# Extra matmuls on constant data in the lookups of a graph network's setup

**Profiler page.** One profiled execution on the slowest core, in us unless ns is written; L12 is line 12 of the kernel. 1 busy time (PEld: TensorE's weight loads), 2 busy tenths in 40 slices (PEclk: granted clock), 3 DMA queues, 4 the chain that ended last, 5 costly groups with the idle time before them and its releaser, 6 DMA issues.

```text
span 1742.1 us, 29285 instructions
## 1 busy us (share of the span) xinstructions
PE 1185.8 (68%) x6235; PEld 912.3 (52%) x6235; DVE 879.5 (50%) x2152; ACT 534.5 (31%) x853; POOL 836.1 (48%) x1023
## 2 busy tenths in 40 slices
PE   7665387596695785776876697579966669995000
PEld 7443133565664665556656565566655656663000
DVE  6434576354363362453563265325633225665886
ACT  4232220232332232223322232233322333332345
POOL 1543201444454355355455365445644545655885
PEclk9655568788797797888897898789988899998555
DMA  0930001513414325225125313541244448444898
GB/s 22 376 102 2 2 1 48 152 55 121 138 61 145 103 78 162 74 103 156 62 93 160 103 67 117 152 124 60 78 131 147 134 137 301 147 171 159 272 335 303
DMA packets 98038, 224.52 MB, mean 129 GB/s; under 512 B 14496, under 2 KB 14496, under 8 KB 97968
## 3 DMA queue, kind: packets, MB, share of 16 engines
q0 software_dynamic: 34432, 104.72, 20.6%
q1 hardware_dynamic: 57200, 107.52, 17.3%
q10 hardware_dynamic: 6336, 11.54, 1.7%
HBM read 137.91 MB, written 85.82 MB: 128 GB/s over the span
## 4 chain that ended last, share of the span: by engine, by line
PE 60%; issue 11%; DMA 9%; DVE 7%; POOL 4%; ACT 3%; another core or an unknown queue 2%; ACTq 1%; DVEq 1%; POOLq 0%; SPq 0%
PE ps_a L1199 19%; PE ps_y L1219 11%; PE ps_y L1220 9%; PE ps_y L1224 9%; DMA rows<-h_rows,slot 5%; PE ps_y L1215 4%; POOL rows L507 3%; DMA rows<-h_rows,idx_f 3%; PE ps_a L1114 2%; DVE agg_t L606 1%; PE ps_a L1180 1%; ACT agg_t L957 1%; PE ps_z L1086 1%; PE ps_a L1182 1%
## 5 line engine op out<-in xcount | busy, mean ns | idle before, releaser
L1199 PE MATMUL ps_a<-sel,rows 128*128 128x128 f32 x2560 | 410.7, 327 | 281.7 <-DVE sel L788 118.9
L1199 PEld LDWEIGHTS ps_a<-sel,rows 128*128 128x128 f32 x2560 | 383.2, 237 | 310.9 <-issue 310.4
L456 POOL DMA_INDIRECT rows<-h_rows,slot x290 | 278.8, 962 | 272.4 <-issue 133.4
L464 POOL TENSOR_TENSOR s_lo<-agg_t,s_hi 128x512 fp32r<-128x512 f32 x168 | 216.7, 1291 | 307.3 <-ACT s_hi L999 307.3
L994 ACT ACTIVATE agg_t<-ps_a 128x508 f32 x320 | 190.4, 595 | 529.7 <-PE ps_a L1199 297.5
L788 DVE TENSOR_SCALAR sel<-iota,by_tile 128x128 f32<-128x128 f32 x344 | 124.9, 367 | 402.1 <-PE ps_a L1199 215.6
L1219 PE MATMUL ps_y<-w_hi,s_hi 128*128 128x512 f32 x672 | 288.5, 429 | 9.0 <-ACT s_hi L999 9.0
L1220 PE MATMUL ps_y<-w_lo,s_hi 128*128 128x512 f32 x672 | 270.6, 403 | 0.0
L861 DVE BATCH_NORM_STATS2 small<-ps_y 128x6 f32<-128x512 f32 x168 | 117.5, 699 | 170.0 <-PE ps_y L1224 168.9
L1224 PE MATMUL ps_y<-w_hi,s_lo 128*128 128x512 f32 x672 | 184.5, 397 | 0.0
L1219 PEld LDWEIGHTS ps_y<-w_hi,s_hi 128*128 128x128 f32 x672 | 129.5, 193 | 74.3 <-issue 51.5
(11 more groups left out here) (209 smaller groups left out, 1263.4 us busy)
## 6 DMA issues: line engine op xcount, KB each, us to landing
h_rows<-rows SPq DMA_DIRECT2D x124, 256.0 KB, 2.0
h_rows<-agg_t SPq DMA_DIRECT2D x1, 20480.0 KB
out<-agg_t SPq DMA_DIRECT2D x78, 256.0 KB
agg_t<-in_x SPq DMA_DIRECT2D x19, 1024.0 KB, 6.2
h_rows<-rows ACTq DMA_DIRECT2D x44, 256.0 KB, 3.3
w_raw<-in_Ws SPq DMA_DIRECT2D x32, 256.0 KB
rows<-h_rows,slot POOLq DMA_INDIRECT x290
rows<-in_ln_g SPq DMA_DIRECT2D x8, 256.0 KB, 3.7
```

What stands on the lines that cost most here:

```text
L456: g.indirect_dma_start(out=rows[:, k, :], out_offset=None, in_=table[:, :], in_offset=bass.IndirectOffsetOnAxis(ap=slot[:, k:k + 1], axis=0))\
L464: g.tensor_tensor(s_lo[:, k, :, :], agg_t[:, :, bass.ds(c * P, P)], s_hi[:, k, :, :].bitcast(f32), ALU.subtract).then_inc(lo_ok, 1)
L1199: m = mm(ps_a[k % GS][:, b, :], rows[:, k, b * P:(b + 1) * P], sel[:, k % GS, :], start=True, stop=True)
```

**Timings so far.**

| what | us |
|---|---|
| median of 3 runs | 1740.03 |
| the runs | 1739.23, 1740.03, 1748.45 |
| profiled execution, its own time | 1743.88 |
| profiled execution, span | 1742.1 |
| TensorE busy, over the span | 1185.8 (68%) |
| VectorE busy | 879.5 (50%) |
| ScalarE busy | 534.5 (31%) |
| GpSimd busy | 836.1 (48%) |

**Reference program.**

```python
deg_out = clip(segment_sum(ones, src), 1); deg_in = clip(segment_sum(ones, dst), 1)
for W, b, g, beta in layers:            # 8 layers, 512 features
    h = h * rsqrt(deg_out)
    agg = segment_sum(h[src], dst) * rsqrt(deg_in)
    h = gelu(layer_norm(agg @ W + b, g, beta))
return layer_norm(x + h)
```

**Change tried.** Matmuls of 128 x 512 on constant data are added. Each multiplies a matrix of ones by 512 columns of one of the turned one-hot tables and writes the bank `ps_z`, which the turned sources, or nothing, overwrite later; no result is read. Two go ahead of each `turn_src` in the first three lookups, four in the fourth lookup, and five behind each chunk of the last two lookups: 60 + 40 + 100 = 200 in all.

```diff
+            def fill(n, some):
+
+                for _ in range(n):
+                    mm(ps_z[:, :], ones_b, some[:, 0:D], start=True, stop=True)
+
             def turn_src(m_no):
 
                 hot, rows_n = ((src_hi, NR), (src_lo, P))[m_no % 2]
                 if m_no > 0:
                     pe.wait_ge(sturned, m_no)
+                fill(2 if m_no < LEVELS * CH else 4, dst_lo_t)
                 for j in range(KB):
                     m = mm(ps_z[0:rows_n, j * P:j * P + P], hot[:, m_no // 2, :, j], ident_b,
                            start=True, stop=True)
...
                     if n < LEVELS and q > first:
                         add_up(q - 1)
+                    if n > LEVELS:
+                        fill(5, src_lo_t)
                 if n < LEVELS:
                     add_up(first + CH - 1)
```

**Forecast.** The prediction took the lookups as a loop through three engines with TensorE on it, three chunks in 11.26 us. About +5, +5 and +3 us were summed to some 11 us, so 1751 us, range 1728 to 1782.

**Outcome.** New time over old: 1.0187, so slower.

The change makes the kernel slower: 1776.4 us median of 8 runs, against 1743.2 us for the kernel before in 8 runs, the three listed with the time before among them. The ratio is 1.0187, with a 95% interval of 1.0167 to 1.0206, so about +33 us. The prediction's likeliest time was 1751 us.

A forecast was written before the change was run, and what follows sets the result against it.

The forecast's parts named there:

- matmuls ahead of the turned sources lengthen the loop: Lookups: turned sources stand on the three-engine chain right ahead of ScalarE's 1.02 us copy, so matmuls ahead of them lengthen it.
- The price of an added matmul: Each added matmul of 512 columns: 0.44 us at half clock, about 0.22 us at full clock, an estimate.
- the clock would be up for a good part of the loops: Lookup loops: clock up for a good part, not all, as TensorE's pauses stay; about +5, +5 and +3 us.
- some -8 + 2 us: If the clock rises to full: about -8 us in the first three lookups and +2 us in the fourth.
- a full clock would give back about 0.7 us a chunk: First four lookups: at full clock the looked-up pair and the shorter matmuls give back some 0.7 us a chunk.
- The forecast of the other side: All six lookups: clock goes to full and stays, shorter looks outweigh the added work; about 1728 us.
- the last two lookups cost +3 to +8 us though their clock rises: Last two lookups: five added matmuls a chunk raise the clock, yet 1.1 us added plus some 0.65 us own work cost +3 to +8.
- The sum itself: Whole kernel: about +5, +5 and +3 us, given as in sum some 11 us, so 1751 us.
- placing isn't helped: Placing stage, where unbroken matmuls already get clock 1.00: no gain from the change.

**Why the prediction missed the size.**

The change made the kernel 1.9% slower (+33 us, from 1743 to 1776 us) where +11 us to 1751 us was forecast as likeliest, with slower at a chance of 0.44. The main cause: the added matmuls of the first four lookups stand ahead of the matmuls that turn the sources, and ScalarE's copy of the turned chunk, its copy of the next product, VectorE's mask and the next sums all wait behind them. Of 36.6 us in the two traces, the first three lookups have 14.5 us and the fourth 15.5 us. With 60 such matmuls put into TensorE's pauses instead, the kernel took 1733.0 us, against 1732.6 us without any, measured beside it.

- **That matmuls ahead of the turned sources lengthen the loop: right.** In the fourth lookup the leg from the sums to ScalarE's copy grew from 1.71 to 3.42 us.
- **The price of an added matmul, 0.44 us at half clock and 0.22 us at full: right.** Four took 1.71 us at half clock and five 1.08 us at full, 0.43 and 0.22 us each. The Trainium skill's page "TensorE: Matmul & The Clock Gate", section "Wait — 56ns, not 53.3ns?", gives 426.7 and 215.7 ns from start to start for 512 columns. These traces agree. It is the columns that cost: with one column instead of 512 in all 200 the kernel took 1736.4 us, +3.6 us.
- **That the clock would be up for a good part of the loops, so +5 us for the first three lookups and +5 us for the fourth: this step failed.** The granted clock was 0.60 in the second and third lookup and 0.56 in the fourth, so TensorE ran at full clock there for about a fifth and an eighth of the time (0.60 = 0.8 x 0.5 + 0.2 x 1.0). Most chunks ran at half clock and paid its price: the first chunk of the fourth lookup went from 4.00 to 5.71 us at 0.50, the four added matmuls in full. 100 x 0.43 = 43 us would be the whole at half clock throughout, some -8 + 2 us was forecast for full clock throughout, and 30.0 us were measured. Where a whole chunk did run at full clock, the added work was about paid back: in a kernel with the added matmuls in the first three lookups only, one chunk of the second took 3.86 us at 1.00, and the same chunk 4.00 and 4.74 us in two traces without any, both at 0.50. Why the clock stayed low is argued and not shown: the added matmuls stood next to other TensorE work and left its waits for the copy and the mask open, and in the one trace with matmuls in those waits the second and third lookup were granted 0.77 and 0.75.
- **That a full clock would give back about 0.7 us a chunk: near, for a chunk at full clock, but the loop didn't gain it.** TensorE's leg from the sums to ScalarE's copy fell from 1.71 to 1.08 us. With the pauses filled, a chunk of the fourth lookup took 3.47 us at 1.00 and another 4.04 us at 0.50, so 0.57 us less. Yet the second to the fourth lookup of that kernel took 115.0 us in sum, and 115.8 us without any added matmuls. One of its chunks took 5.06 us at full clock: ScalarE's copy began 2.11 us after the turned matmuls did, where 0.43 us is enough elsewhere in that trace; the cause stays open. The forecast of the other side, 1728 us if the clock went full, was not reached by either kernel; a loop at full clock throughout was not run.
- **That the last two lookups cost +3 to +8 us though their clock rises: right, but the sum took the low end.** They cost 6.9 us, at a granted clock of 0.88 over the two, where +3 us was added up. Five matmuls a chunk make TensorE the slowest engine, at 1.72 us a chunk against 1.47 us, which is about 5 us for 20 chunks (an estimate). With three a chunk these lookups took 34.7 us, against 35.4 us with none.
- **The sum itself: wrong by 2 us.** The forecast's +5, +5 and +3 us make 13 us and not 11, so 1753 us by its own terms; 14.5, 15.5 and 6.9 us were measured.
- **That placing isn't helped: right.** 45.8 us before, 45.7 us after.

The rows of the chunks named here, from one chunk's sums to the next's (length, busy time and count of PE, PEld, DVE, ACT and POOL, granted clock, DMA share, GB/s). The first chunk of the fourth lookup before and after the change; then the chunk of the second lookup, without added matmuls in two traces and with two at full clock; then three chunks of the kernel with filled pauses:

```profile
163.76:167.76 4.00, 1.68 (x15) 0.94 (x15) 0.75 (x3) 1.50 (x2) 1.89 (x2) 0.50 0.05 2
178.24:183.95 5.71, 3.39 (x19) 1.55 (x19) 0.75 (x3) 1.50 (x2) 1.89 (x2) 0.50 0.04 1
...
84.31:89.05 4.74, 2.60 (x23) 1.85 (x23) 1.33 (x5) 1.50 (x2) 1.88 (x2) 0.50 1.04 375
86.01:90.01 4.00, 2.60 (x23) 1.85 (x23) 1.34 (x5) 1.50 (x2) 1.88 (x2) 0.50 1.04 375
87.94:91.80 3.86, 2.48 (x25) 1.80 (x25) 1.34 (x5) 1.50 (x2) 1.89 (x2) 1.00 1.04 378
...
160.29:164.33 4.04, 3.35 (x18) 1.41 (x19) 0.79 (x3) 1.50 (x2) 1.89 (x2) 0.50 0.04 2
179.15:182.62 3.47, 2.13 (x18) 1.07 (x18) 0.76 (x4) 1.50 (x2) 2.05 (x3) 1.00 0.05 2
102.12:107.18 5.06, 2.81 (x27) 1.72 (x26) 1.06 (x3) 1.51 (x2) 2.63 (x3) 1.00 0.08 7
```

How much of the first lookup's 2.7 us belongs to the change stays open: without added matmuls there it took 33.8 us in one trace and 35.5 us in another.

**What to carry to other kernels.**

Work that is added to keep an engine's clock up must stand where that engine waits anyway: find the wait in the timeline, and put the work behind the last instruction that others wait for. Ahead of such an instruction the added columns are paid on the loop, here mostly at the slow clock's price. Before adding up what a faster clock gives back, ask for how much of the loop it will be granted: here most chunks paid the half clock's price of the added work and few got the full clock.

**What the runs showed of the hardware.**

- In single traces, filling the pauses went with a higher granted clock than adding work beside other work: 0.77 and 0.75 in the second and third lookup with 36 matmuls in pauses; 0.60 in both, and 0.71 and 0.63 in another kernel, with 40 ahead of the turned sources; 0.54 and 0.50 with 40 of one column; 0.50 and 0.54, and 0.59 and 0.55, with none. In the 20 us from 120 us on, the changed kernel's TensorE was busy 14.79 us at a clock of 0.50 throughout.
- Identical code ran with different clocks in different executions: the second lookup without any added matmuls was granted 0.50 and took 38.3 us in one trace, and 0.59 and 36.0 us in another. The clock alone doesn't explain it: one chunk of that lookup took 4.74 us in the one and 4.00 us in the other, both at 0.50. A difference of two microseconds in one such stage of a single trace is no effect of a change.
